# Attention over a graph in seven slices of 448 sources in place of eight of 400, the two slice buffers changing places between the layers

## The chip, the core and the metric

The kernel runs as one program on one core of a Trainium2 chip. A core has five engines with queues of their own: TensorE (PE: matmuls into PSUM), VectorE (DVE), ScalarE (ACT), GpSimd (POOL) and SyncE (SP), which here issues all DMAs. They meet only at semaphores. The metric is the time of one execution on the device in microseconds; less is better.

## What is computed

Four graph networks stand one behind the other as residual blocks on 3125 nodes of 128 features and 50,000 edges. The third is the one that the change touches, two layers of attention and an output product:

```python
def _attention(x, row, col, n_nodes):
    scores = jnp.sum(x[row] * x[col], axis=-1)
    scores = jax.nn.leaky_relu(scores, negative_slope=0.2)
    w = jax.nn.softmax(scores, axis=0)          # over all edges
    msgs = w[:, None] * x[col]
    return jax.ops.segment_sum(msgs, row, num_segments=n_nodes)

# _L2_gnn_ref: twice, with one head
h = jax.nn.relu(x @ W0 + b0);  x = _attention(h, src, dst, n)
h = jax.nn.relu(x @ W1 + b1);  x = _attention(h, src, dst, n)
return x @ W2 + b2

# around it
h = jnp.maximum(_layernorm(x, axis=-1), 0.0)
x = x + _L2_gnn_ref(h, edge_index, ...)
h = jnp.maximum(_layernorm(x, axis=-1), 0.0)
x = x + _L3_gnn_ref(h, edge_index, ...)         # two graph convolutions
```

All entries of h are at least 0, so the scores are too, and the leaky ReLU changes nothing.

## The kernel before

**The adjacency.** The edges are counted once into a dense matrix `A` of 3200 x 3200 numbers in fp16 (25 tiles of 128 destinations x 3200 sources, `TILES` and `NPAD`). Aggregation is then a matmul with `A`. It fills 160,000 of the bytes that each partition has. A copy with the sources as rows, `At`, stands in DRAM.

**The attention.** It doesn't need `A` itself, and its buffers lie over it (`carve`, L181 to L196). The sources are cut into `SLICES` slices of `SW` columns. For each slice there is a score buffer `Z[b]` (25 tiles x `SW`, fp32) and an edge buffer `Ab[b]` (the same in fp16), for b = 0 and 1, and a slice uses b = its number modulo 2. `Z[0]`, `Ab[0]` and the mask come first and end inside tile `EARLY` of the adjacency, `Z[1]` and `Ab[1]` end inside tile `NEXT`, and `XT`, which carries the features between layers, ends before tile `GONE`. Before, these are 10, 20 and 23.

For every slice and tile j:
- `scores` (L921): TensorE multiplies tile j of the transposed hidden state `HT` with the slice's columns of it, fp32, 128 x `SW` into one of five PSUM banks.
- `masked` (L1408): VectorE multiplies the scores by the mask (the edge counts clipped to 1 by `edges`, L1395, five tiles at once), writes `Z[b]` and keeps the row's peak.
- When all tiles are masked: `slice_peak`, `turn_peak` (L936), `slice_top`, `spread_top` (L940) and `slice_neg` bring the slice's peak to all partitions, going to and fro between VectorE and TensorE.
- `exps` (L693): ScalarE takes the exponential of all tiles, less the peak.
- `weights` (L1415): VectorE multiplies by the edge counts in `Ab[b]` and sums the rows.
- `weighted` (L931): TensorE multiplies tile j of `H` with `Z[b]` and accumulates over the 25 tiles; ScalarE copies the sum to `XT` (L695).

The order is written out by hand. One `step(c, b)` interleaves, on TensorE and on VectorE, the weighting of slice c with the scores and masks of slice c + 1, on TensorE with a lead of seven score products. The first slice of a layer has its scores alone, woven with the transposes of `HT` (L912), and the last has its weighting alone. At a layer's end each slice's sum is scaled by its share in the softmax (L1482, L1486), and L902 makes the next hidden state.

**Loads.** SyncE loads the edges of a slice in five transposing DMAs (L455) from `At` into `Ab[b]`. Each waits until `weights` has used the same five tiles of the slice two before it.

**After the attention.** The adjacency has to come back for the two convolutions. SyncE reads tiles 0 to `EARLY` (L472) once the last slice's masks and the last slice but one's sums are done, tiles `EARLY` to `NEXT` (L475) when all weighted products are done, and the rest up to `GONE` (L481) behind four of the stores of x (L482). GpSimd adds the identity to the tiles' diagonal blocks after each read (L553, semaphore `s_self`), and its program has the powers of the layer norm (`norm_power`, L521) between the second addition and the third. Those powers give VectorE the shift (L1030, L1031), ScalarE the ReLU (L596) and the fp16 split (L607), and TensorE the passes of the convolutions (L770).

Of the kernel before, what the change touches and what calls it, by code (L numbers as in the profile page):

```python
# [13 lines left out]
P = 128  # L14
# [46 lines left out]

SLICES = 8
SW = NPAD // SLICES
TURN_EVERY = 3
# [38 lines left out]
def build(nc, t, ctx):  # L103
# [35 lines left out]
    top = take(2)[0:1, 0:1]  # L139
    neg_top = take(SLICES)  # L140
    least = take(2)[:, 0:1]
    wts = take(SLICES)
    sums = take(SLICES)
    total = take(2)
    scale8 = take(SLICES)
    bcol = take(2)
# [225 lines left out]
    W = NPAD + P  # L372

    def diagonal(a, b):

        return Aflat[:, a * W:b * W].rearrange("p (t w) -> p t w", w=W)[:, :, 0:P]
# [8 lines left out]
    def _(sp):  # L385
# [61 lines left out]
        for l in range(2):  # L447
# [10 lines left out]
            with sp.Fori(0, SLICES // 2) as i:  # L458
                c = i * 2
                load(c, 0)  # L460
                load(c + 1, 1)
        sp.wait_ge(s_hls, SLICES)
        sp.wait_ge(s_hlv, SLICES)
        sp.wait_ge(s_xbb, 2 * BLOCKS)
# [35 lines left out]
    def _(pool):  # L500
# [47 lines left out]
        for w, (a, b) in enumerate(((0, EARLY), (EARLY, NEXT), (NEXT, GONE))):  # L548
            if w == 2:
                for c in range(BLOCKS):  # L550
                    norm_power(3, c)
            pool.wait_ge(s_back[w], 16)
            pool.tensor_tensor(diagonal(a, b), diagonal(a, b), ident16.unsqueeze(1).broadcast_to([P, b - a, P]),  # L553
                               ALU.add).then_inc(s_self, 1)

    @block.scalar
    def _(act):
# [115 lines left out]
        for l in range(2):  # L673
# [23 lines left out]
            with act.Fori(0, SLICES // 2) as i:  # L697
                c = i * 2
                exps(c, 0)
                exps(c + 1, 1)  # L700
            act.wait_ge(s_fs, 3 * l + 1)
# [7 lines left out]
    def _(pe):  # L709
# [182 lines left out]
        for l in range(2):  # L892
# [4 lines left out]
            for c in range(SLICES):  # L897
                k = SLICES * l + c
                if c >= 4:

                    pe.wait_ge(s_hlv if c % 2 else s_hls, SLICES // 2 * l + c // 2 - 1)
                pe.matmul(psum[:, c % 4, 0:SW], wmat[:, l, :], XT[:, c * SW:(c + 1) * SW], start=True, stop=True)\  # L902
                    .then_inc(s_hl, 1)
            pe.wait_ge(s_hls, SLICES // 2 * (l + 1))
            pe.wait_ge(s_hlv, SLICES // 2 * (l + 1))

# [53 lines left out]
            pe.wait_ge(s_hts, PIECES * (l + 1))  # L960
            with pe.Fori(0, (SLICES - 2) // 2) as i:
                c = i * 2
                step(c, 0)
                step(c + 1, 1)
            step(SLICES - 2, 0)
            turn_peak(SLICES - 1)
            spread_top(SLICES - 1)
            for j in range(TILES):
                weighted(SLICES - 1, 1, j)

# [19 lines left out]
    def _(dve):  # L990
# [289 lines left out]
        for first, tiles, of in ((0, 16, deg[0]), (16, 8, deg[1][:, 0:2, :]), (24, 1, deg[1][:, 2:3, 3:4])):  # L1280
# [7 lines left out]
                          ident16.unsqueeze(1).broadcast_to([P, TILES - 1, P]), ALU.add).then_inc(s_self, 1)  # L1288
        lastd = A[:, TILES - 1, (TILES - 1) * P:]
        dve.tensor_tensor(lastd, lastd, ident16, ALU.add).then_inc(s_self, 1)  # L1290

# [91 lines left out]
        dve.wait_ge(s_w, 16 * 18)  # L1383
        dve.wait_ge(s_agg, 2 * 4 * BLOCKS)
        for l in range(2):
            for c in range(1, SLICES, 2):
# [69 lines left out]
            for j in range(TILES):  # L1456
                if j % SBANKS == 0:
                    edges(0, 0, j)
                masked_waits(0, j)
                masked(0, j)  # L1460
            with dve.Fori(0, (SLICES - 2) // 2) as i:
                c = i * 2
                step(c, 0)
                step(c + 1, 1)
            step(SLICES - 2, 0)
            slice_peak(SLICES - 1)
            slice_top(SLICES - 1)
            slice_neg(SLICES - 1)
            for j in range(TILES):
                weights(SLICES - 1, 1, j)  # L1470
            slice_sum(SLICES - 1, 1)

# [61 lines left out]
```

## Time and profile before

| | |
|---|---|
| median of 3 runs | 1556.8 us (1555.15 to 1558.57) |
| the profiled execution | 1555.2 us, span 1553.4 us |
| TensorE busy | 1317.1 us, 85% of the span |
| VectorE busy | 1023.1 us, 66% |
| ScalarE busy | 534.9 us, 34% |
| GpSimd busy | 73.0 us, 5% |
| attention, first L902 to last scaling | about 766 to 1354 us |

The span runs from the first to the last instruction of the profiled execution; 1.8 us lie around it. Busy time is the time in which an engine executes, and a pipelined engine may show neighbours overlapping. The chain of work that ended last is followed back from the last instruction to whatever released it, and tells which of several busy engines a stage waits for. Times in the views are microseconds from the start of the span.

### The profile page before, as it was taken

What the parts mean: (1) busy time and instruction counts of PE and PEld (TensorE: products, weight loads), DVE (VectorE), ACT (ScalarE), POOL (GpSimd) and SP (SyncE); (2) the same over time, 40 slices, a digit from 0 to 9 for tenths busy, and PEclk for the clock granted to TensorE, in tenths of its full rate; (3) what the DMA queues carried; (4) which work ended last, traced back from release to release, by engine and by line L of the source; (5) the groups of instructions that cost most, each with busy time, mean ns of one, the idle gap of its engine ahead of it and who ended that gap; (6) DMA issues with size and microseconds to landing.
All of it is one profiled execution on the core that took longest, in us unless ns stands there. A gap on an engine that the chain in (4) does not pass through costs nothing.

```text
span 1553.4 us, 21998 instructions
## 1 busy us (share of the span) xinstructions
PE 1317.1 (85%) x6097; PEld 757.1 (49%) x6097; DVE 1023.1 (66%) x3309; ACT 534.9 (34%) x990; POOL 73.0 (5%) x64
## 2 busy tenths in 40 slices
PE   1766767688895979989599999998999999759797
PEld 1221111156554757657355555555555555447575
DVE  8899888844554342344388878885888888653422
ACT  6455767632225010010343334452344433330100
POOL 5000000001112000000200000000000000020000
PEclk9997555589998989989799999999999999879899
DMA  2000000033540000010614333350333332750010
GB/s 52 1 0 1 1 1 1 0 137 123 194 173 19 0 0 1 0 43 0 136 30 80 79 80 67 66 112 22 67 67 80 76 73 44 315 213 0 20 40 24
DMA packets 196337, 94.72 MB, mean 61 GB/s; under 512 B 165048, under 2 KB 189855, under 8 KB 196255
## 3 DMA queue, kind: packets, MB, share of 16 engines
q1 hardware_dynamic: 196254, 93.82, 22.4%
q8 instruction: 27, 0.44, 0.1%
q14 instruction: 56, 0.45, 0.1%
HBM read 27.49 MB, written 25.36 MB: 34 GB/s over the span
## 4 chain that ended last, share of the span: by engine, by line
PE 69%; DVE 19%; issue 5%; DVEq 3%; ACT 3%; DMA 1%; SPq 0%; POOL 0%; ACTq 0%; POOLq 0%
PE psum L770 26%; PE psum L931 18%; PE psum L921 18%; DVE adjacency L1142 7%; DVE arena L1115 4%; PE psum L859 2%; DVEq L1142 2%; PE psum L788 1%; DVEq L1131 1%; PE psum L800 1%; PE psum L794 1%; PE psum L902 1%; DVE arena L1243 1%; DVE arena L1241 1%; ACT arena L626 1%
## 5 line engine op out<-in xcount | busy, mean ns | idle before, releaser
L770 PE MATMUL psum<-adjacency,arena 128*128 (+1 forms) x3000 | 438.6, 305 | 46.4 <-ACT arena L611 16.1
L770 PEld LDWEIGHTS psum<-adjacency,arena 128*128 128x128 f16 x3000 | 294.4, 100 | 180.1 <-issue 50.3
L921 PE MATMUL psum<-arena 128*128 (+1 forms) x800 | 319.6, 501 | 1.5 <-ACT arena L678 1.5
L931 PE MATMUL psum<-adjacency,arena 128*128 128x400 f32 x800 | 315.3, 503 | 3.5 <-DVE adjacency L1415 3.5
L726 PE MATMUL psum<-arena 125*128 125x500 f16 x400 | 190.9, 529 | 87.8 <-DVE arena L1115 80.6
L1415 DVE CUSTOM_DVE_ANT_0 adjacency<-adjacency 128x400 f32<-128x400 f32 x400 | 225.0, 572 | 17.1 <-ACT adjacency L693 6.9
L1408 DVE CUSTOM_DVE_ANT_0 adjacency<-adjacency,psum 128x400 f32<-128x400 f16 x400 | 225.6, 566 | 7.1 <-PE psum L921 4.5
L693 ACT ACTIVATE adjacency<-adjacency,arena 128x400 f32<-128x400 f32 x400 | 209.4, 614 | 46.4 <-DVE arena L1432 46.4
L931 PEld LDWEIGHTS psum<-adjacency,arena 128*128 128x128 f32 x800 | 152.0, 191 | 123.0 <-issue 6.0
L921 PEld LDWEIGHTS psum<-arena 128*128 128x128 f32 x800 | 147.5, 189 | 111.2 <-issue 3.4
L579 ACT ACTIVATE arena<-psum 128x500 f16<-128x500 f32 x276 | 161.8, 588 | 100.4 <-PE psum L726 50.8
L726 PEld LDWEIGHTS psum<-arena 125*128 125x128 f16 x400 | 45.4, 113 | 233.2 <-DVE arena L1115 209.4
L1115 DVE TENSOR_SCALAR arena<-arena 125x500 f16<-125x500 f16 x400 | 128.9, 344 | 23.2 <-issue 22.3
L1142 DVE TENSOR_TENSOR adjacency<-adjacency,arena 128x500 f16 x276 | 115.2, 417 | 9.5 <-ACT arena L579 6.7
L1308 DVE TENSOR_SCALAR arena<-psum 128x320 f32<-128x320 f32 x50 | 24.6, 492 | 138.2 <-PE psum L770 136.4
L607 ACT ACTIVATE arena<-arena 128x640 f16<-128x640 f32 x30 | 23.8, 804 | 234.0 <-DVE arena L1359 229.9
L695 ACT ACTIVATE adjacency<-psum 128x400 f32 x16 | 8.1, 504 | 261.0 <-PE psum L931 261.0
L1318 DVE TENSOR_TENSOR arena<-psum,arena 128x640 f32<-128x640 f32 x25 | 20.6, 825 | 94.2 <-PE psum L859 94.2
L626 ACT ACTIVATE arena<-psum,arena 128x128 f32<-128x128 f32 x100 | 37.7, 457 | 98.0 <-PE psum L794 98.0
L1395 DVE TENSOR_SCALAR adjacency<-adjacency 128x2000 f16<-128x2000 f16 x80 | 54.1, 676 | 0.9 <-issue 0.9
L1110 DVE TENSOR_TENSOR arena<-arena 125x512 f16<-125x512 f16 x100 | 41.8, 418 | 0.0
L1209 DVE SCALAR_TENSOR_TENSOR arena<-arena 128x640 f32<-128x640 f32 x30 | 25.9, 874 | 23.7 <-ACT arena L607 23.7
(160 smaller groups left out, 797.9 us busy)
## 6 DMA issues: line engine op xcount, KB each, us to landing
adjacency_by_src<-adjacency SPq DMA_DIRECT2D x5, 4000.0 KB, 12.7
adjacency<-adjacency_by_src SPq DMA_DIRECT2D x2, 8000.0 KB, 22.4
x_after_l<-arena SPq DMA_DIRECT2D x10, 320.0 KB, 4.8
arena<-x_after_l SPq DMA_DIRECT2D x10, 320.0 KB, 4.7
arena<-in_x SPq DMA_DIRECT2D x8, 320.0 KB
adjacency<-adjacency_by_src SPq DMA_DIRECT2D x1, 2400.0 KB, 10.9
adjacency<-adjacency_by_src SPq DMA_TRANSPOSE x80, 4.3
out<-arena SPq DMA_DIRECT2D x4, 320.0 KB
```

The lines of the kernel that those rows point to most:

```text
L579: act.activation(counts[:, u % COUNTS, :], psum[:, u % BANKS, 0:KEYS], ACT.Copy).then_inc(s_cnt, 1)
L626: last = act.activation(gel[:, k, :], psum[:, 6, k * P:(k + 1) * P], ACT.Gelu, bias=beta[:, k:k + 1], scale=gamma[:, k:k + 1])
L693: act.activation(Z[b][:, j, :], Z[b][:, j, :], ACT.Exp, bias=neg_top[:, ds(c, 1)]).then_inc(s_e, 1)
L726: pe.matmul(psum[:, u % BANKS, 0:KEYS], hot_slo[:, k % HOTS // GROUP, :, k % GROUP], hot_key[:, k % HOTS, :], start=(k == first), stop=(k ...
L770: last = pe.matmul(psum[:, bank, 0:HALF], parts[:, k, tt, :], A[:, tt, ds(c * BW + h * HALF, HALF)], start=start, stop=stop)
L921: pe.matmul(psum[:, j % SBANKS, 0:SW], HT[:, j * P:(j + 1) * P], HT[:, ds(c * SW, SW)], start=True, stop=True).then_inc(s_s, 1)
L931: pe.matmul(psum[:, 5 + b, 0:SW], H[:, j, :], Z[b][:, j, :], start=(j == 0), stop=(j == TILES - 1))\
L1115: return dve.tensor_scalar(hot_key[:, b, :], iota16[0:EC, :], keyT[:, ds(chunk, 1)], None, ALU.is_equal)
L1142: dve.tensor_tensor(win, win, counts[:, u % COUNTS, :].rearrange("p (t w) -> p t w", w=WIN), ALU.add).then_inc(s_acc, 1)
L1395: dve.tensor_scalar(mask[:, SBANKS * h:SBANKS * (h + 1), :], Ab[b][:, j:j + SBANKS, :], 1.0, None, ALU.min).then_inc(s_mask, 1)
L1408: dve.tensor_tensor_reduce(Z[b][:, j, :], mask[:, j % (2 * SBANKS), :], psum[:, j % SBANKS, 0:SW], 1.0, 0.0, ALU.mult, ALU.max, rowmax[:, ...
L1415: dve.tensor_tensor_reduce(Z[b][:, j, :], Z[b][:, j, :], Ab[b][:, j, :], 1.0, 0.0, ALU.mult, ALU.add, rowsum[:, b, j:j + 1]).then_inc(s_p, 1)
```

## The change

`SLICES` becomes 7 and `SW` 448, so the slices cover 3136 sources, which is enough for 3125 nodes; the last 64 columns of `HT` are set to zero once. With an odd number of slices, the slice buffer is chosen by (slice + layer) modulo 2. Layer 0 begins and ends with buffer 0, layer 1 begins and ends with buffer 1. All seven-slice loops now run three times over two slices with the last slice behind them, and the last step that stood unrolled behind the loop is gone. The even slices (4) and the odd (3) have thresholds of their own. `EARLY`, `NEXT` and `GONE` follow from the buffer sizes and become 11, 22 and 25, so the third addition of GpSimd now reaches the last diagonal block and is made in two parts.

```diff
-SLICES = 8
-SW = NPAD // SLICES
+SLICES = 7
+SW = 448
+EVENS = (SLICES + 1) // 2
+ODDS = SLICES // 2
...
+    last_diagonal = A[:, TILES - 1, (TILES - 1) * P:]
+
...
             with sp.Fori(0, SLICES // 2) as i:
                 c = i * 2
-                load(c, 0)
-                load(c + 1, 1)
-        sp.wait_ge(s_hls, SLICES)
-        sp.wait_ge(s_hlv, SLICES)
+                load(c, l)
+                load(c + 1, 1 - l)
+            load(SLICES - 1, l)
+        sp.wait_ge(s_hls, 2 * EVENS)
+        sp.wait_ge(s_hlv, 2 * ODDS)
...
             pool.wait_ge(s_back[w], 16)
+            if b == TILES:
+                b -= 1
+                pool.tensor_tensor(last_diagonal, last_diagonal, ident16, ALU.add)
             pool.tensor_tensor(diagonal(a, b), diagonal(a, b), ident16.unsqueeze(1).broadcast_to([P, b - a, P]),
                                ALU.add).then_inc(s_self, 1)
...
             with act.Fori(0, SLICES // 2) as i:
                 c = i * 2
-                exps(c, 0)
-                exps(c + 1, 1)
+                exps(c, l)
+                exps(c + 1, 1 - l)
+            exps(SLICES - 1, l)
...
-                    pe.wait_ge(s_hlv if c % 2 else s_hls, SLICES // 2 * l + c // 2 - 1)
+                    if c % 2:
+                        pe.wait_ge(s_hlv, ODDS * l + c // 2 - 1)
+                    else:
+                        pe.wait_ge(s_hls, EVENS * l + c // 2 - 1)
...
-            with pe.Fori(0, (SLICES - 2) // 2) as i:
+            with pe.Fori(0, SLICES // 2) as i:
                 c = i * 2
-                step(c, 0)
-                step(c + 1, 1)
-            step(SLICES - 2, 0)
+                step(c, l)
+                step(c + 1, 1 - l)
             turn_peak(SLICES - 1)
             spread_top(SLICES - 1)
             for j in range(TILES):
-                weighted(SLICES - 1, 1, j)
+                weighted(SLICES - 1, l, j)
...
+        dve.memset(HT[:, SLICES * SW:], 0.0)
...
             for j in range(TILES):
                 if j % SBANKS == 0:
-                    edges(0, 0, j)
+                    edges(0, l, j)
                 masked_waits(0, j)
-                masked(0, j)
-            with dve.Fori(0, (SLICES - 2) // 2) as i:
+                masked(l, j)
+            with dve.Fori(0, SLICES // 2) as i:
                 c = i * 2
-                step(c, 0)
-                step(c + 1, 1)
-            step(SLICES - 2, 0)
+                step(c, l)
+                step(c + 1, 1 - l)
```

TensorE at the end of the attention's second layer, before: behind the loop (L961) stands a step of its own, whose score (L921) and weighted (L931) products alternate; the piece shows its head and the last slice's end, L936 and L940 being the peak's two small products and L972 the sums'. The names are those of the memories.

```order
L961 REGISTER_ALU
L961 COMPARE_AND_BRANCH
L921 MATMUL psum<-arena 128x400 x2
L936 MATMUL psum<-arena 1x128
L921 MATMUL psum<-arena 128x400 x2
L940 MATMUL psum<-arena 128x1
L921 MATMUL psum<-arena 128x400 x3
L931 MATMUL psum<-adjacency,arena 128x400
```

The same place after the change, where the numbers of the lines have moved (weighted is L943, the peak's products L948 and L952):

```order
L973 REGISTER_ALU
L973 COMPARE_AND_BRANCH
L948 MATMUL psum<-arena 1x128
L952 MATMUL psum<-arena 128x1
L943 MATMUL psum<-adjacency,arena 128x448 x25
L983 MATMUL psum<-arena 128x7
L991 MATMUL psum<-arena,adjacency 128x128 x25
```

The last slice's 25 weighted products now follow the loop directly; one step of 50 products is gone.

SyncE's queue at the end of the attention, before (the three reads of the adjacency are the rows of 3200 columns):

```order
L466 DMA arena<-in_L_gnn_W 128x128
L467 DMA arena<-in_L_gnn_b 128x128
L472 DMA adjacency<-adjacency_by_src 128x10x3200
L475 DMA adjacency<-adjacency_by_src 128x10x3200
L482 DMA x_after_l<-arena 128x5x128 x4
L481 DMA adjacency<-adjacency_by_src 128x3x3200
L482 DMA x_after_l<-arena 128x5x128
```

and after:

```order
L471 DMA arena<-in_L_gnn_W 128x128
L472 DMA arena<-in_L_gnn_b 128x128
L477 DMA adjacency<-adjacency_by_src 128x11x3200
L480 DMA adjacency<-adjacency_by_src 128x11x3200
L487 DMA x_after_l<-arena 128x5x128 x4
L486 DMA adjacency<-adjacency_by_src 128x3x3200
L487 DMA x_after_l<-arena 128x5x128
```

The order stays; the first and the second read have 11 tiles each in place of 10.

GpSimd's last instructions, before (the additions of the identity and, between them, the powers of the norm):

```order
L538 TENSOR_TENSOR arena<-arena 128x25
L521 TENSOR_TENSOR arena<-arena 128x5 x6
L546 TENSOR_TENSOR arena<-arena 128x640 x5
L553 TENSOR_TENSOR adjacency<-adjacency,arena 128x10x128 x2
L521 TENSOR_TENSOR arena<-arena 128x5 x5
L553 TENSOR_TENSOR adjacency<-adjacency,arena 128x3x128
```

and after:

```order
L543 TENSOR_TENSOR arena<-arena 128x25
L526 TENSOR_TENSOR arena<-arena 128x5 x6
L551 TENSOR_TENSOR arena<-arena 128x640 x5
L561 TENSOR_TENSOR adjacency<-adjacency,arena 128x11x128 x2
L526 TENSOR_TENSOR arena<-arena 128x5 x5
L560 TENSOR_TENSOR adjacency<-adjacency,arena 128x128
L561 TENSOR_TENSOR adjacency<-adjacency,arena 128x2x128
```

Two additions are a tile larger, the third is split in two, and the powers keep their place behind the second.

## Rows read from the trace of the kernel before

**Rows 1.** The page, parts 1 and 2: busy us and share; granted clock in tenths.

```profile
PE 1317.1 (85%) x6097; PEld 757.1 (49%) x6097; DVE 1023.1 (66%) x3309; ACT 534.9 (34%) x990; POOL 73.0 (5%) x64
...
PEclk9997555589998989989799999999999999879899
```

**Rows 2.** The page, part 5, costliest groups: busy us, mean ns, idle before.

```profile
L921 PE MATMUL psum<-arena 128*128 (+1 forms) x800 | 319.6, 501 | 1.5 <-ACT arena L678 1.5
L931 PE MATMUL psum<-adjacency,arena 128*128 128x400 f32 x800 | 315.3, 503 | 3.5 <-DVE adjacency L1415 3.5
...
L1415 DVE CUSTOM_DVE_ANT_0 adjacency<-adjacency 128x400 f32<-128x400 f32 x400 | 225.0, 572 | 17.1 <-ACT adjacency L693 6.9
L1408 DVE CUSTOM_DVE_ANT_0 adjacency<-adjacency,psum 128x400 f32<-128x400 f16 x400 | 225.6, 566 | 7.1 <-PE psum L921 4.5
L693 ACT ACTIVATE adjacency<-adjacency,arena 128x400 f32<-128x400 f32 x400 | 209.4, 614 | 46.4 <-DVE arena L1432 46.4
...
L1395 DVE TENSOR_SCALAR adjacency<-adjacency 128x2000 f16<-128x2000 f16 x80 | 54.1, 676 | 0.9 <-issue 0.9
```

**Rows 3.** Chain that ended last, attention: start us, length us, work, instructions.

```profile
1072.47 2.02 PE psum L921 x6
...
1116.61 4.70 PE psum L931 x14
...
1150.85 4.70 PE psum L931 x14
```

**Rows 4.** Views of two lines' matmuls: duration in ns, least, median and most.

```profile
L921 PE MATMUL psum<-arena x800: 497/499/603, 774.3 to 1321.4; 128*128 x120, 128*128 128x400 f32 x40
...
L788 PE MATMUL psum<-arena x50: 590/592/697, 332.8 to 468.5; 128*128 128x512 f32 x50
```

**Rows 5.** Timeline of VectorE inside a step: start us, length us, operation.

```profile
804.22 0.57 DVE L1415 CUSTOM_DVE_ANT_0 adjacency<-adjacency 128x400 f32<-128x400 f32 x1
...
804.71 0.57 DVE L1408 CUSTOM_DVE_ANT_0 adjacency<-adjacency,psum 128x400 f32<-128x400 f16 x1
```

**Rows 6.** The same chain, end of layer 0 and of layer 1.

```profile
1056.37 2.80 DVE adjacency L1486 x8
...
1321.93 4.70 PE psum L931 x14
...
1329.22 18.74 PE psum L931 x50
```

**Rows 7.** Timeline of SyncE, GpSimd, VectorE and the chain after the last slice.

```profile
1326.66 0.40 SPq L472 DMA_DIRECT2D adjacency<-adjacency_by_src  x1
1347.97 0.39 SPq L475 DMA_DIRECT2D adjacency<-adjacency_by_src  x1
...
1370.81 0.80 SPq L481 DMA_DIRECT2D adjacency<-adjacency_by_src  x1
...
1348.74 2.60 POOL L553 TENSOR_TENSOR adjacency<-adjacency,arena 128x1280 f16<-128x1280 f16 x1 [577.09 <-DMA adjacency<-adjacency_by_src]
1370.90 2.60 POOL L553 TENSOR_TENSOR adjacency<-adjacency,arena 128x1280 f16<-128x1280 f16 x1 [19.56 <-DMA adjacency<-adjacency_by_src]
1373.45 5.71 POOL L521 TENSOR_TENSOR arena<-arena 128x5 f32<-128x5 f32 x5
...
1056.10 0.23 DVE L1482 TENSOR_SCALAR arena<-arena 128x8 f32<-128x8 f32 x1
...
1349.34 2.03 DVE L1482 TENSOR_SCALAR arena<-arena 128x8 f32<-128x8 f32 x1
...
1369.68 0.16 DVE L1019 TENSOR_SCALAR arena<-arena 128x5 f32<-128x5 f32 x1
...
1379.75 15.79 PE psum L770 x100
```

**Rows 8.** Busy time by stretch, its last three numbers granted clock, DMA share, GB/s.

```profile
1330.00:1340.00 10.00, 10.00 (x27) 5.51 (x26) 10.00 (x41) 10.00 (x21) 0.00 (x0) 0.86 1.02 426
...
1348.00:1349.00 1.00, 0.06 (x1) 0.00 (x0) 0.07 (x1) 0.69 (x2) 0.26 (x1) 1.00 0.00 0
```

More of the change, by code:

```diff
@@ L139, in build @@
     top = take(2)[0:1, 0:1]
-    neg_top = take(SLICES)
+    neg_top = take(SLICES + 1)[:, 0:SLICES]
     least = take(2)[:, 0:1]
-    wts = take(SLICES)
-    sums = take(SLICES)
+    wts = take(SLICES + 1)[:, 0:SLICES]
+    sums = take(SLICES + 1)[:, 0:SLICES]
     total = take(2)
-    scale8 = take(SLICES)
+    scale8 = take(SLICES + 1)[:, 0:SLICES]
     bcol = take(2)
@@ L899, in _ @@
                 if c >= 4:
-                    pe.wait_ge(s_hlv if c % 2 else s_hls, SLICES // 2 * l + c // 2 - 1)
+                    if c % 2:
+                        pe.wait_ge(s_hlv, ODDS * l + c // 2 - 1)
+                    else:
+                        pe.wait_ge(s_hls, EVENS * l + c // 2 - 1)
                 pe.matmul(psum[:, c % 4, 0:SW], wmat[:, l, :], XT[:, c * SW:(c + 1) * SW], start=True, stop=True)\
                     .then_inc(s_hl, 1)
-            pe.wait_ge(s_hls, SLICES // 2 * (l + 1))
-            pe.wait_ge(s_hlv, SLICES // 2 * (l + 1))
+            pe.wait_ge(s_hls, EVENS * (l + 1))
+            pe.wait_ge(s_hlv, ODDS * (l + 1))
             def turned(n):
@@ L1288, in _ @@
                           ident16.unsqueeze(1).broadcast_to([P, TILES - 1, P]), ALU.add).then_inc(s_self, 1)
-        lastd = A[:, TILES - 1, (TILES - 1) * P:]
-        dve.tensor_tensor(lastd, lastd, ident16, ALU.add).then_inc(s_self, 1)
+        dve.tensor_tensor(last_diagonal, last_diagonal, ident16, ALU.add).then_inc(s_self, 1)
         passes = [0]
@@ L1469, in _ @@
             for j in range(TILES):
-                weights(SLICES - 1, 1, j)
-            slice_sum(SLICES - 1, 1)
+                weights(SLICES - 1, l, j)
+            slice_sum(SLICES - 1, l)
             dve.wait_ge(s_nt, SLICES * (l + 1))
```

## The prediction

> **What bounds the kernel now.** I read the profile in this order. First the busy shares and the clock row: TensorE is busy 85% of the span, and in the 2.4 GHz stretches of the attention (slices 20 to 34 of the clock row) it is granted nearly full speed [rows 1]. The reader should not stop there, since the share is a mean over stages. Second, the costliest groups: the two products of the attention, the scores and the weighted sums, together hold 635 us of TensorE, with 1.5 and 3.5 us of idle time ahead of them; the two VectorE groups of 225 us each and ScalarE's 209 us stand beside them [rows 2]. Their counts say what an instruction is: 400 score products (8 slices of 25 tiles, two layers) are 800 matmul instructions, so one fp32 product is two. Third, the chain of work that ended last, inside the attention: it runs through products nearly everywhere. Seven products in a row take 4.70 us, 0.672 us each, and the same piece returns after 34.24 us, which is one step (25 weighted products of a slice and 25 score products of the next): 50 x 0.672 = 33.6 us and 0.64 us for the two small products in which the slice's peak is turned and spread [rows 3]. Three score products of the first slice of a layer take 2.02 us, the same 0.672 each. So TensorE sets the pace of steps and first slices.
>
> **What a wider product costs.** The duration of one fp32 matmul is 499 ns at 400 columns and 592 ns at 512 [rows 4]: 93 ns for 112 columns, 0.83 ns a column, and two instructions to a product. 48 more columns are 2 x 48 x 0.83 = 80 ns, so a product of 448 takes 0.752 us. That is the ratio of the columns, 1.12: almost nothing of the 0.672 is fixed. Bounds: no growth at all (0.672) is excluded by the row at 512; growth by more than the columns is seen nowhere.
>
> **Steps.** Before, a layer has 7 steps of 34.24 us, 239.7 us. After, it has 6 of 50 x 0.752 + 0.64 = 38.24 us, 229.4 us. The 0.64 is kept, because it is made of products and reductions whose size does not change. Per layer -10.2 us. This is two gains in one: 3136 source columns in place of 3200, and one handover fewer.
>
> **Cover in the steps.** VectorE must stay under 1.504 us per tile pair (two products). Its masking and its weighting start 0.49 us apart [rows 5], and one clipping of the edges per five tiles takes 0.68 us [rows 2] and, with the 0.16 us of wait behind it, costs 0.83 us: 2 x 0.493 + 0.83 / 5 = 1.15 us against TensorE's 1.344. The 48 columns cost it about 50 ns an operation at one element a nanosecond (its 566 ns for 400 elements give 1.4 ns as the dearest reading, 68 ns), and the clipping at most 0.10 us: 2 x 0.543 + 0.90 / 5 = 1.27 us, 1.30 us by the dearest reading. ScalarE's exponentials (614 ns) need one in 1.504 us. Both stay hidden with the same share of slack. The transposing loads become 70 of 573 KB for 80 of 512 KB; five are needed in 38 us, and a slice is loaded a whole step ahead. The swap of the two buffers between the layers keeps alternation across the layer boundary, where an odd number of slices would break it: the first load of layer 1 waits, as before, for the last slice but one of layer 0. I cost it at nothing; if the load of that slice came late, a first slice would wait, and the cover is one whole last slice (about 20 us).
>
> **First and last slice of a layer.** The first slice is 25 score products with nothing to overlap them, so it grows by 25 x 0.080 = 2.0 us. The last slice is 25 weighted products: 18.74 us in the chain for 50 instructions, against 16.8 at 0.672 [rows 6]. The 1.9 us above that stand at its start, where the clock fell after 2.6 us with almost no work: over the 10 us from 1330 the granted clock is 0.86 [rows 8], so near 3 us of them at the lower level of 1.2 GHz. It is a loss per stretch of time and stays. So +2.0 us here as well. The wait ahead of it holds one exponential and one weighting of the wider tile, +0.1. The eight hidden-state products lose 64 columns (2 x 64 x 0.83 = -0.1 us), and the scaling of the result, 2.80 us for 8 pieces of 400, becomes 7 pieces of 448 (0.35 to 0.375 each, 2.63 us), -0.17 [rows 6]. The memset of 64 columns on VectorE lies under the first products: nothing.
>
> **Layer 0 in all:** -10.2 + 2.0 + 2.0 + 0.1 - 0.1 - 0.2 = -6.4 us.
>
> **Layer 1 up to its last slice:** -10.2 + 2.0 - 0.1 = -8.3 us.
>
> **The tail is where the change costs.** The slice buffers lie over the adjacency, which is read back for the last two graph layers. I follow one path [rows 7]. At 1326.66 the first read starts (10 tiles); at 1347.97, when the last weighted product is done, the second (10 tiles). It lands at about 1370.9, where GpSimd adds the diagonal (2.60 us), and only then, in GpSimd's own order, do the five powers of the layer norm run, although VectorE had left the last of their inputs by 1369.84. Powers, shift, ReLU and split follow, and TensorE begins the next pass at 1379.75. The second read therefore gates, not the norm. Wider slices push the cuts to 11, 11 and 3 tiles. A tile is 128 x 3200 x 2 bytes = 0.819 MB, and the first read runs at 426 GB/s [rows 8]: 1.92 us a tile. Relative to the start of the last slice, the second read is issued 2.1 us later, takes 1.92 us more, and the addition grows from 10 to 11 tiles, 0.26 us: +4.3 us. The first read gets its tile for nothing: its data end over 1 us before the second's begin (a microsecond at 0 GB/s [rows 8]), and its 1.92 us more are met by the 2.1 us by which the second is issued later. The third read keeps its 3 tiles (22 to 24 in place of 20 to 22); the extra addition of one tile, some 0.3 us, is covered: the third read is issued at 1370.81, its three tiles are 5.8 us of data, and TensorE, which takes 15.79 us for the 25 tiles of its first block [rows 7], comes to tile 20 only at about 1392.4 (after the change to tile 22). In all the tail gives back more than a quarter of the gain.
>
> A page rule bears on the term of 1.92 us. The row shows 426 GB/s from DRAM. The Trainium skill ("DMA: Bandwidth & Descriptors", section "Where 436 GB/s comes from") says that for HBM to SBUF the HBM side, about 358 GB/s, binds; by that figure a tile would be an estimated 2.3 us and the time 0.4 us longer. The trace does not agree with that figure, and the sum goes by the rows.
>
> A second one bears on the addition. VectorE's small TENSOR_SCALAR at L1482 took 2.03 us in layer 1, ending with GpSimd's addition, and 0.23 us in layer 0, where none ran [rows 7]. The Trainium skill ("SBUF — State Buffer", section "SBUF: two separate sides") calls the port pair of these two engines an exclusive lock, held for a whole instruction; the trace agrees. After the change both start at nearly the same offset again, so VectorE would be held some 0.3 us longer. Both readings give the same time, for that chain has 3.6 us to spare at the powers (1373.45 against 1369.84).
>
> **Sum.** -6.4 - 8.3 + 4.3 = -10.4 us. Against the profiled execution (1555.2 us, of it 1553.4 span): 1544.8. The median of the three runs is 1556.8, 1.6 above it, so the forecast on that scale is 1546.4 us.
>
> **Rivals.**
> (a) The read grows twice. If the first read's data are not out before the second's begin, the second also waits for the first's extra tile: +1.9 us, 1548.3. For it: the margin is little over 1 us, and the stores of x share the engines. Against: issue and data both move by the same 2 us. Chance 0.10.
> (b) The read is hidden. If powers and read change their order by the norm's later arrival, or the read's extra tile costs nothing, the tail gives back only the 2.1 us of the wider last slice: 1544.2. Against: GpSimd's program order, which the change leaves. Chance 0.10.
> (c) VectorE becomes the pace, the case that ends slower. Its place is the step, its price 12 steps x 25 = 300 tile pairs, so 3 us for each 0.01 us of excess. From 1.504 us a pair it decides, and at 1.504 + 10.4 / 300 = 1.54 the whole gain is gone; 1.56 gives some +6 us, 1563. For it: the mask operation reads PSUM and slice buffers that now start elsewhere in memory, and 1.15 of 1.344 is not a wide margin. Against: it would have to grow by 35% for 12% more elements. Chance 0.05.
> (d) The change does not do what it says: the layer boundary is broken by the odd count, and layer 1 begins only when its first slice is loaded late. Its five loads are 2.87 MB, 6.7 us at 426 GB/s, and an estimated 10 with the gaps between five DMAs: 1556, no change. Chance 0.02.
>
> **How the numbers follow.** Forecast 0.73, (a) 0.10, (b) 0.10, (c) 0.05, (d) 0.02. A measurement of this kernel can tell about 0.2%, 3.1 us, from no change. All of the first three lie below 1553.7, so faster 0.93, within 0.02, slower 0.05. The range takes in (a) and (b) and, on each side, the 1 us by which a median of such runs wanders: 1543.0 to 1549.6.
>
> **What would show it.** In the profile after: seven weighted products in about 5.26 us and a period of 38.2 us (if 38.2 holds but VectorE's idle time at the steps vanishes, (c) is near); the last slices at 20.7 us; the first read landing about 24 us after its issue, the second 24.9; TensorE's next pass beginning 57.4 us after the last slice's start, before 53.1; the passes behind it unchanged. A step of over 39 us, or a second read over 27 us, would make the prediction wrong.

## The result, and the profile after

The changed kernel takes 1544.9 us (median of 3 runs, 1544.3 to 1545.7), the kernel before 1556.8: ratio 0.9924, 95% interval 0.9901 to 0.9946. Timed again, beside 29 runs of before, it took 1545.3 against 1557.9, ratio 0.9919 (0.9906 to 0.9932), a gain of 12.6 us (10.6 to 14.6). The forecast was 10.4 us and 1546.4 us. Direction, mechanism and range held. The size came out 1.5 to 2.2 us small, and what that is made of is only partly settled below.

In the lists below, scores are L933 (before L921), weighted sums L943 (L931), masking L1419 (L1408), weighting L1426 (L1415), exponentials L701 (L693), the clipping L1406 (L1395) and the passes of the convolutions L779 (L770).

The costliest groups of the attention after the change, from the page (count, busy us, mean ns, idle before and its releaser), beside [rows 2]:

```profile
L933 PE MATMUL psum<-arena 128*128 (+1 forms) x700 | 307.1, 541 | 1.5 <-ACT arena L686 1.5
L943 PE MATMUL psum<-adjacency,arena 128*128 128x448 f32 x700 | 300.2, 538 | 3.4 <-DVE adjacency L1426 3.4
...
L1426 DVE CUSTOM_DVE_ANT_0 adjacency<-adjacency 128x448 f32<-128x448 f32 x350 | 213.7, 622 | 18.6 <-PE psum L933 9.1
L1419 DVE CUSTOM_DVE_ANT_0 adjacency<-adjacency,psum 128x448 f32<-128x448 f16 x350 | 214.5, 616 | 10.4 <-PE psum L933 6.2
L701 ACT ACTIVATE adjacency<-adjacency,arena 128x448 f32<-128x448 f32 x350 | 197.3, 654 | 44.4 <-DVE arena L1443 44.4
...
L1406 DVE TENSOR_SCALAR adjacency<-adjacency 128x2240 f16<-128x2240 f16 x70 | 51.7, 739 | 0.0
```

There are 700 matmul instructions a group in place of 800. VectorE's two groups cost 50 ns more an operation and ScalarE's 40 ns; the clipping went from 676 to 739 ns. The idle time ahead of TensorE's products stayed at 1.5 and 3.4 us: nothing that got longer came out from under its cover.

The chain that ended last (start, length, work), beside [rows 3, 6, 7]:

```profile
1068.73 2.26 PE psum L933 x6
...
1117.82 5.26 PE psum L943 x14
...
1156.03 5.26 PE psum L943 x14
...
1308.83 5.26 PE psum L943 x14
1316.66 19.04 PE psum L943 x50
...
1370.51 15.31 PE psum L779 x100
```

Seven products take 5.26 us, so 0.751 us each, and the step returns after 38.21 us. The last slice, begun at 1316.66, took 19.04 us, hardly more than the 18.74 before, where I had expected 20.7. The next pass starts at 1370.51, 56.6 us after the last peak was turned (1313.93); before it was 53.3.

SyncE and GpSimd after the last slice, beside [rows 7]:

```profile
1314.12 0.40 SPq L477 DMA_DIRECT2D adjacency<-adjacency_by_src  x1
1335.72 0.39 SPq L480 DMA_DIRECT2D adjacency<-adjacency_by_src  x1
...
1338.27 2.93 POOL L561 TENSOR_TENSOR adjacency<-adjacency,arena 128x1408 f16<-128x1408 f16 x1 [564.24 <-DMA adjacency<-adjacency_by_src]
1361.42 2.84 POOL L561 TENSOR_TENSOR adjacency<-adjacency,arena 128x1408 f16<-128x1408 f16 x1 [20.22 <-DMA adjacency<-adjacency_by_src]
1364.22 5.71 POOL L526 TENSOR_TENSOR arena<-arena 128x5 f32<-128x5 f32 x5
1372.10 0.75 POOL L560 TENSOR_TENSOR adjacency<-adjacency,arena 128x128 f16<-128x128 f16 x1 [2.17 <-DMA adjacency<-adjacency_by_src]
1372.81 0.91 POOL L561 TENSOR_TENSOR adjacency<-adjacency,arena 128x256 f16<-128x256 f16 x1
```

The order is as before: first read, addition, second read, addition, and only then the five powers. The first read, issued at 1314.12, lands at 1338.2 (24.1 us), the second, issued at 1335.72, at 1361.3 (25.6 us; before 22.9). The first addition took 2.93 us and the second 2.84 (before 2.60 each).

Where the clock stood and how fast the reads ran (columns as in [rows 8]):

```profile
1317.00:1327.00 10.00, 10.00 (x28) 5.05 (x27) 10.00 (x37) 10.00 (x19) 0.00 (x0) 1.00 1.01 424
...
1347.00:1359.00 12.00, 3.79 (x30) 3.22 (x28) 10.80 (x62) 0.00 (x0) 0.00 (x0) 0.76 1.01 414
1359.00:1361.30 2.30, 0.00 (x0) 0.00 (x0) 0.00 (x0) 0.00 (x0) 0.00 (x0) 0.50 1.09 335
```

In the ten microseconds from just after the last slice's start the granted clock stayed at 1.00; before, the ten from the same point had 0.86 [rows 8]. The second read runs at 414 GB/s until 1359 and, with the stores of x in the queue, at 335 in the 2.3 us that are left until it lands.

### Where the time went, stage by stage

Two traces of each kernel, all from the rows of TensorE (L902, L936 and L770 before; L914, L948 and L779 after). Us:

| stage | before | before, again | after | after, again | mean change | forecast |
|---|---|---|---|---|---|---|
| up to the first hidden product | 766.3 | 768.3 | 768.7 | 768.5 | +1.3 | 0 |
| layer 0 of the attention | 292.9 | 292.9 | 285.3 | 286.4 | -7.0 | -6.4 |
| layer 1 up to its last peak | 267.3 | 267.3 | 259.9 | 258.8 | -7.9 | -8.3 |
| last peak to the next pass | 53.3 | 54.1 | 56.6 | 59.0 | +4.1 | +4.3 |
| the rest | 173.6 | 173.0 | 172.6 | 172.3 | -0.9 | 0 |
| span | 1553.4 | 1555.5 | 1543.1 | 1545.0 | -10.4 | -10.4 |

The step is exact to 0.01 us in all four traces. What wanders, by up to 2.5 us each, is the stages in which TensorE comes out of a wait. One of these waits is followed by the hidden-state products at the head of layer 1 (L902 before, L914 after), here in the chains of before, of after and of after, again:

```profile
1059.21 7.33 PE psum L902 x16
```

```profile
1054.00 8.36 PE psum L914 x14
```

```profile
1054.87 7.19 PE psum L914 x14
```

They took longest in the trace in which layer 0's last slice had kept its clock. Over all 14 traces of this study, those products took 7.2 to 7.3 us in three of the four in which layer 0's last slice started slowly (8.3 in the fourth), and 7.8 to 8.4 us in nine of the ten others (7.1 in the tenth). So a fall that is spared at the last slice mostly comes some 23 us later and takes back 0.5 to 1.2 of the 1.7 us.

### The profile page after: what moved, and what is told of

The parts are those of the page before. It is cut to its first block, busy times and chain, and to the rows that moved or that the text cites. A ratio compares the mean times of both kernels' runs of the same rounds, so it can differ in the third digit from the quotient of the medians.

```text
span 1543.1 us, 21160 instructions
## 1 busy us (share of the span) xinstructions
PE 1302.9 (84%) x5887; PEld 718.0 (47%) x5887; DVE 1005.0 (65%) x3088; ACT 522.3 (34%) x938; POOL 74.2 (5%) x65
## 4 chain that ended last, share of the span: by engine, by line
PE 69%; DVE 19%; issue 5%; ACT 3%; DVEq 3%; DMA 1%; SPq 0%; POOL 0%; ACTq 0%; POOLq 0%
PE psum L779 26%; PE psum L933 17%; PE psum L943 17%; DVE adjacency L1153 7%; DVE arena L1126 4%; PE psum L868 2%; DVEq L1153 2%; PE psum L797 1%; DVEq L1142 1%; PE psum L914 1%; PE psum L803 1%; PE psum L809 1%; DVE arena L1254 1%; DVE arena L1252 1%; ACT arena L634 1%
## 5 line engine op out<-in xcount | busy, mean ns | idle before, releaser
L779 PE MATMUL psum<-adjacency,arena 128*128 (+1 forms) x3000 | 439.2, 305 | 48.8 <-issue 17.9
L779 PEld LDWEIGHTS psum<-adjacency,arena 128*128 128x128 f16 x3000 | 294.8, 100 | 183.1 <-issue 53.2
L933 PE MATMUL psum<-arena 128*128 (+1 forms) x700 | 307.1, 541 | 1.5 <-ACT arena L686 1.5
L943 PE MATMUL psum<-adjacency,arena 128*128 128x448 f32 x700 | 300.2, 538 | 3.4 <-DVE adjacency L1426 3.4
L1426 DVE CUSTOM_DVE_ANT_0 adjacency<-adjacency 128x448 f32<-128x448 f32 x350 | 213.7, 622 | 18.6 <-PE psum L933 9.1
L1419 DVE CUSTOM_DVE_ANT_0 adjacency<-adjacency,psum 128x448 f32<-128x448 f16 x350 | 214.5, 616 | 10.4 <-PE psum L933 6.2
L701 ACT ACTIVATE adjacency<-adjacency,arena 128x448 f32<-128x448 f32 x350 | 197.3, 654 | 44.4 <-DVE arena L1443 44.4
L943 PEld LDWEIGHTS psum<-adjacency,arena 128*128 128x128 f32 x700 | 132.2, 189 | 133.6 <-issue 112.5
L933 PEld LDWEIGHTS psum<-arena 128*128 128x128 f32 x700 | 129.0, 189 | 123.1 <-issue 108.4
L703 ACT ACTIVATE adjacency<-psum 128x448 f32 (+1 forms) x14 | 7.6, 543 | 256.4 <-PE psum L943 256.4
L1328 DVE TENSOR_TENSOR arena<-psum,arena 128x640 f32<-128x640 f32 x25 | 20.6, 825 | 94.2 <-PE psum L868 94.2
L1406 DVE TENSOR_SCALAR adjacency<-adjacency 128x2240 f16<-128x2240 f16 x70 | 51.7, 739 | 0.0
## 6 DMA issues: line engine op xcount, KB each, us to landing
adjacency<-adjacency_by_src SPq DMA_DIRECT2D x2, 8800.0 KB, 24.9
```

Of the source, the lines that this page charges most:

```text
L701: act.activation(Z[b][:, j, :], Z[b][:, j, :], ACT.Exp, bias=neg_top[:, ds(c, 1)]).then_inc(s_e, 1)
L779: last = pe.matmul(psum[:, bank, 0:HALF], parts[:, k, tt, :], A[:, tt, ds(c * BW + h * HALF, HALF)], start=start, stop=stop)
L933: pe.matmul(psum[:, j % SBANKS, 0:SW], HT[:, j * P:(j + 1) * P], HT[:, ds(c * SW, SW)], start=True, stop=True).then_inc(s_s, 1)
L943: pe.matmul(psum[:, 5 + b, 0:SW], H[:, j, :], Z[b][:, j, :], start=(j == 0), stop=(j == TILES - 1))\
L1406: dve.tensor_scalar(mask[:, SBANKS * h:SBANKS * (h + 1), :], Ab[b][:, j:j + SBANKS, :], 1.0, None, ALU.min).then_inc(s_mask, 1)
L1419: dve.tensor_tensor_reduce(Z[b][:, j, :], mask[:, j % (2 * SBANKS), :], psum[:, j % SBANKS, 0:SW], 1.0, 0.0, ALU.mult, ALU.max, rowmax[:, ...
```

## The experiments

Ratios are to the kernel before, run on the same chip beside each; 0.2% is 3.1 us. Gains in us are worked out from the ratio unless said otherwise; the medians differ from it by up to 2.3 us, and where that matters both are given.

### The kernel before and the changed kernel once more

> The kernel before, unchanged, for a second trace. Its ratio to itself must be 1.000 within 0.2%. Question: is the loss of 1.9 us at the start of each layer's last slice (25 weighted products in 18.5 and 18.7 us instead of 16.8) a habit of this kernel or chance of one execution? Theory 'handover': TensorE's granted clock falls each time after the 2.6 us without work, so both last slices again take 18.4 to 18.8 us. Rival 'chance': one or both take 16.8 to 17.2 us. The stages ahead of the attention should begin and end within 2.5 us of the first trace.

> The changed kernel, unchanged, timed more closely and traced again. Forecast for the ratio from the first three runs 0.9924, so 1544 to 1547 us. Theory 'chance': in this trace at least one last slice again shows the slower start (20.5 us for 25 products) or the second read is issued at another offset, and the time is then nearer to the forecast of 1546.4. Theory 'wider products keep the clock': both last slices take 19.0 us again, as in the first trace.

Before, again: ratio 0.9992 (0.9981 to 1.0003), last slices 18.51 and 18.73 us. After, again: 0.9919. Its last slices took 20.74 us in both layers, where the first trace has 19.04 twice. The chain at the last slice of layer 1, and the same ten microseconds as above (third number from the right the clock, there 1.00):

```profile
1308.53 5.26 PE psum L943 x14
...
1316.36 20.74 PE psum L943 x50
```

```profile
1317.00:1327.00 10.00, 10.00 (x23) 4.84 (x23) 10.00 (x37) 10.00 (x19) 0.00 (x0) 0.83 1.01 422
```

The same program, the same wait of 2.7 us, and this time the clock fell: 20.74 - 19.04 = 1.7 us. So my 20.7 us for the last slice was right for one execution and wrong for the other. "Wider products keep the clock" is refuted.

### The tail's part alone

```diff
+    carve(11 * NPAD // 2 - cut[0])
     EARLY = cut[0] * 2 // NPAD
...
+    carve(22 * NPAD // 2 - cut[0])
     NEXT = cut[0] * 2 // NPAD
...
```

> The kernel before with eight slices of 400, but its buffers padded so that the three reads of the adjacency have 11, 11 and 3 tiles as in the changed kernel, and the last diagonal block is added apart: the tail's part of the change alone. My theory, the second read gates the norm's powers and so the next pass: the 22 tiles now are read back to back, since the second is issued at 21.3 us while the first needs 24, so the second read takes 22.9 + 2 x 1.92 less the gap of about 1.1 us, 25.6 us, the addition 0.26 more, and the kernel +3.0 us (+2.2 to +4.1), 1559.8. Rival, the read is hidden behind the norm: 0. Rival, only bytes of the second read count: +2.2.

GpSimd after the last slice (last peak turned at 1327.89, second read issued at 1349.40):

```profile
1352.43 3.07 POOL L558 TENSOR_TENSOR adjacency<-adjacency,arena 128x1408 f16<-128x1408 f16 x1 [578.61 <-DMA adjacency<-adjacency_by_src]
1374.44 2.84 POOL L558 TENSOR_TENSOR adjacency<-adjacency,arena 128x1408 f16<-128x1408 f16 x1 [18.94 <-DMA adjacency<-adjacency_by_src]
1377.24 5.71 POOL L523 TENSOR_TENSOR arena<-arena 128x5 f32<-128x5 f32 x5
```

Ratio 1.0017 (1.0006 to 1.0028), +2.6 us (0.9 to 4.4). The first read takes 24.3 us here and the second 25.0. The forecast of 3.0 lies inside and 0 is excluded; 2.2, the rival that counts only the second read's own bytes, can't be told from 3.0. In the trace the next pass begins 55.7 us after the last peak, where the two traces of before have 53.3 and 54.1. The larger reads alone cost some 2 to 2.6 us (the medians give 1.9), with slices, steps and everything else as before. In the whole change it comes on top that the last slice itself is longer.

### The columns alone

Eight slices, but of 392 columns instead of 400, so that they cover the same 3136 sources; loads stay 400 wide (`LW`).

```diff
-SW = NPAD // SLICES
+SW = 392
+LW = 400
...
-mask[:, SBANKS * h:SBANKS * (h + 1), :], Ab[b][:, j:j + SBANKS, :], 1.0
+mask[:, SBANKS * h:SBANKS * (h + 1), :], Ab[b][:, j:j + SBANKS, 0:SW], 1.0
```

> Eight slices of 392 columns (3136 sources like the changed kernel) with the number of slices, the buffers, the width of the loads and the reads of 10, 10 and 3 tiles as before: the saved columns alone. If the product's time goes by columns, 0.672 us becomes 0.659, 800 products save 10.7 us and the kernel takes 1546.1. If most of the gain came from the slice that is gone (handovers and fixed costs), this kernel saves under 4 us, 1553 or more. The outputs are complete.

It gained nothing: 1.0001 (0.9989 to 1.0013). By the letter of the expectation the rival had won. The page and the chain say otherwise:

```profile
L1398 DVE TENSOR_SCALAR adjacency<-adjacency 128x1960 f16<-128x1960 f16 x80 | 93.6, 1169 | 0.0
```

```profile
829.84 1.58 PE psum L933 x4
...
864.37 2.76 issue
867.77 1.40 PE psum L923 x4
...
898.98 1.58 PE psum L933 x4
```

The clipping now reads 392 of every 400 columns, five rows that no longer join, and takes 1169 ns where 2000 elements in one piece took 676. Which part of the new layout costs it (the break between the rows, their odd number, or the 392 written in one piece) these runs don't separate. VectorE falls behind, and at the loop's turn its wait (2.76 us of "issue") is no longer covered by TensorE's seven products. Two steps take 69.1 us (829.84 to 898.98), 34.6 each, instead of the 33.6 that the products make. The run had changed two things, so I took the second away.

```diff
-    mask = carve(SBANKS * SW).bitcast(FP16).rearrange("p (b n) -> p b n", b=2 * SBANKS)
+    mask = carve(SBANKS * LW).bitcast(FP16).rearrange("p (b n) -> p b n", b=2 * SBANKS)
...
-mask[:, j % (2 * SBANKS), :], psum
+mask[:, j % (2 * SBANKS), 0:SW], psum
```

> Eight slices of 392 columns with the clipping of the edges left at its full contiguous 400 columns, since the run with clipping of 392 of 400 took 1169 ns instead of 676 for it and lost the gain. Loads, reads and number of slices as before. If the lost gain was VectorE's slower clipping, steps now last 33.6 to 33.7 us (34.22 before) and the kernel saves 9 to 11 us, 1547 to 1549. Rival: columns aren't what is paid in the steps, the steps stay above 34.0 us and the time at 1556 or more. The outputs are complete.

```profile
L1398 DVE TENSOR_SCALAR adjacency<-adjacency 128x2000 f16<-128x2000 f16 x80 | 54.1, 676 | 0.0
```

```profile
823.60 4.61 PE psum L933 x14
...
857.20 4.61 PE psum L933 x14
...
890.73 4.61 PE psum L933 x14
```

Clipping 676 ns again, steps 33.57 us, ratio 0.9919 (0.9905 to 0.9933), -12.6 us (-11.7 by the medians), where I had expected 9 to 11. That is the whole gain of the change within the intervals (that the two ratios agree to the fourth digit is luck), without a slice fewer and without larger reads. So what pays are the 64 columns that are never computed. What is left of the change, two handovers of 0.64 us fewer against larger reads at 2 to 2.6 us, is too small for these intervals. The pair also measures VectorE's cover: 0.49 us more on one operation in five tiles cost all of it.

### Does the second read gate the next pass?

```diff
         for w, (a, b) in enumerate(((0, EARLY), (EARLY, NEXT), (NEXT, GONE))):
-            if w == 2:
+            if w == 1:
                 for c in range(BLOCKS):
                     norm_power(3, c)
             pool.wait_ge(s_back[w], 16)
```

> The changed kernel with one move in GpSimd's program: the five powers of the layer norm stand before the wait for the second read of the adjacency instead of behind it. My theory, the second read gates the next pass only through that order: TensorE starts the pass some 49.5 us after the last peak is turned instead of 56.6 to 59.0, tile 11 (needed 7 us later) is there by then, and the kernel gains 7 to 9 us over the changed one, 1536 to 1538. Rival, something else holds the pass (data of tile 0, the stores, the split): no gain, 1545.

GpSimd and the chain in this run of the changed kernel:

```profile
1338.55 2.84 POOL L561 TENSOR_TENSOR adjacency<-adjacency,arena 128x1408 f16<-128x1408 f16 x1 [563.76 <-DMA adjacency<-adjacency_by_src]
1349.49 1.17 POOL L526 TENSOR_TENSOR arena<-arena 128x5 f32<-128x5 f32 x1 [8.11 <-DVE arena L1030]
...
1359.80 1.17 POOL L526 TENSOR_TENSOR arena<-arena 128x5 f32<-128x5 f32 x1 [1.41 <-DVE arena L1030]
1364.35 3.03 POOL L561 TENSOR_TENSOR adjacency<-adjacency,arena 128x1408 f16<-128x1408 f16 x1 [3.38 <-DMA adjacency<-adjacency_by_src]
```

```profile
1357.88 7.00 issue
1364.88 15.99 PE psum L779 x100
```

The first power now runs at 1349.49, as soon as VectorE has its input, and the pass begins at 1364.88, while the second read's addition is still running: 50.5 us after the last peak instead of 56.6 and 59.0. Ratio 0.9875 (0.9858 to 0.9893), 1540.3 us. The chain ahead of it is VectorE's norm and 7.0 us that it can give to nobody ("issue"), in which the last power (1359.80), ScalarE's ReLU and the split run. The theory holds: the read gates only because the powers stand behind it. I had expected 49.5 us and 1536 to 1538.

With the read off the chain, something else comes onto it: GpSimd's first addition holds VectorE up in its scaling (L1492 takes 2.25 us in this chain, 0.24 in layer 0 of the first trace).

> The kernel before with the five powers ahead of the wait for the second read. If the read gates there too, TensorE starts the pass 5 us after the last norm input, 48 to 49.5 us after the last peak instead of 53.3 to 54.1, and the kernel gains 4 to 6 us, 1552 to 1553. Beside the run with the same move on the changed kernel (1540.3) it gives the value of seven slices where the tail's reads don't gate: forecast -12.6 us, against -10.4 where they do.

The same move on the kernel before: 0.9965 (0.9951 to 0.9978), 1551.4 us, pass 48.5 us after the last peak. The seven slices are then worth 0.9875 / 0.9965 = 0.9910, 14.1 us (by the two intervals 10.6 to 17.4), against 12.6 us where the reads gate. The sign is the forecast one, but the difference of 1.5 us is not told by these runs, and by the medians it is 11.7 us, the other way.

> Eight slices of 392 columns, clipping at 400 wide, and the powers ahead of the second read. Forecast: -12.6 us of the columns (measured) and -4.8 us of the move, 1540. If seven slices are worth more than eight narrow ones once the reads don't gate (one handover of 0.64 us less in each layer), the changed kernel with the same move stays 1 to 2 us ahead; if not, they are equal.

Eight of 392 with the move: 0.9898 (0.9883 to 0.9913), 1541.0 us. It is level with the changed kernel and the move within the intervals; its pass begins 47.1 us after the last peak.

### What the idle handover costs

Extra products, whose results nobody uses, while TensorE waits for the last slice's first weighted tile: three on the kernel before, two on the changed one.

```diff
             spread_top(SLICES - 1)
+            for j in range(3):
+                pe.matmul(psum[:, j, 0:SW], HT[:, j * P:(j + 1) * P], HT[:, 0:SW], start=True, stop=True)
```

> The kernel before with three extra score products into free banks after the last peak of each layer has been spread, so that TensorE works 2.0 of the 2.1 us in which it waits for the first weighted tile. Their results are used by nobody. Theory 'handover', the granted clock falls because of that idle time: the last slices take 16.8 to 17.1 us instead of 18.5 and 18.7, and the kernel gains about 2.5 us less 0.6 for the extra products, 1556. Rival 'chance', the fall comes whatever stands there: last slices of 16.8 and of 18.7 mixed as before, kernel 0 to +0.6 us.

> The changed kernel with two extra score products (1.5 us) in the same place, their results used by nobody. Theory 'handover': last slices 18.8 us in both layers, never 20.7, and the time at the lower end of the changed kernel's runs, 1544. Rival 'chance': some last slice still takes 20.7 us, no gain.

The chain at the last slice of layer 1 in the first of the two:

```profile
1331.90 16.81 PE psum L931 x50
```

Its last slices take 16.81 us in both layers (16.95 from the start of the first weighted product, which overlaps the filler) in place of 18.5 to 18.7, those of the second run 19.05 and 19.04. In all traces of this study there are 22 last slices without the filler, of which 10 start slow (18.4 to 18.7, or 20.7 us with 448 columns), and 6 with it, none of which does. With chances of 12 in 22 six in a row would come about once in forty, and once in twenty if the 10 in 28 are dealt out at random. So that the fall needs the idle wait is likely, but not beyond doubt. With the wait it doesn't come each time: 6 of 8 last slices with 400 columns, 3 of 8 with 448, 1 of 6 with 392. What decides it the traces don't tell.

On the time of the whole kernel the filler does little: 0.9993 (0.9982 to 1.0004) and 0.9905 (0.9888 to 0.9921), against 1.0 and 0.9919. Neither is told from no gain. The traces show where the 1.7 us go. In layer 0 the hidden-state products behind the slice are slower, 8.14 us instead of 7.33. In layer 1 of the kernel before the second read is issued 1.4 us sooner, 20.1 us after the last peak, but lands 44.7 us after it, as in the two traces without the filler (44.4 and 45.1), and the read gates.

> The changed kernel with the powers ahead of the second read and two extra score products at the handover to the last slice (results used by nobody). Forecast: last slices 19.0 us in both layers, pass 4 at 49 us after the last peak, and 1 to 2 us less than with the powers alone, 1538.5 to 1539.5. Rival, the extra products bring nothing that a measurement tells: 1540.3 again.

Both together: 0.9883 (0.9868 to 0.9898), 1537.6 us, runs from 1532.3 to 1541.2. Last slices 19.0 us, the pass 46.9 us after the last peak in the trace, 3.7 sooner than with the move alone: 1.7 us are the clock, and 2.0 that GpSimd's first addition now comes only as VectorE ends its scaling. This run and the one with the move alone (0.9875) are level all the same. Either is 6 to 7 us ahead of the changed kernel (5 to 8 by the medians) and 18 to 20 ahead of the kernel before (17 to 19).

### The swap of the buffers undone

Both layers begin with buffer 0; the loads of layer 1 wait for all weightings of layer 0, VectorE's first masks there for all its weighted products, and the first read for the last weighted product.

```diff
-                load(c, l)
-                load(c + 1, 1 - l)
-            load(SLICES - 1, l)
+                load(c, 0)
+                load(c + 1, 1)
+            load(SLICES - 1, 0)
...
+            if l:
+                sp.wait_ge(s_p, TILES * (SLICES + 2))
...
-        sp.wait_ge(s_pv, TILES * (2 * SLICES + 1))
+        sp.wait_ge(s_pv, TILES * (2 * SLICES + 2))
```

> The changed kernel without the swap: in both layers the even slices use buffer 0, so that slice 6 of layer 0 and slice 0 of layer 1 share it, and the last slice of layer 1 stands in the buffer that the first read overwrites. The loads of layer 1 wait for all weightings of layer 0 and the first read for the last weighted product. My theory: the layer boundary costs little (the loads start some 6 us before the last weighted product and 14 us before they are needed; 0 to 2 us), the tail much: both reads now follow the last slice, 22 tiles at 1.92 us, so the second lands some 44 us after it instead of 25 and the kernel takes +18 to +20 us over the changed one, 1563 to 1566, slower than before. Rival: the boundary is the dear part, with TensorE waiting over 5 us at the first slice of layer 1.

The chain behind the last slice:

```profile
1319.82 19.05 PE psum L945 x50
...
1339.33 46.37 DMA adjacency<-adjacency_by_src
1385.77 2.84 POOL adjacency L563
...
1394.86 5.23 PE psum L781 x19
```

Ratio 1.0055 (1.0040 to 1.0071), 1565.9 us, 20.6 above the changed kernel. Layer 0 takes 285.4 us, the same as with the swap (285.3), and the first score product of layer 1 comes 9.1 us behind its first hidden-state product in both, so the boundary costs nothing; layer 1's steps lost 0.25 us at each turn of the loop. The pass begins 77.8 us after the last peak instead of 57, because 22 tiles are read behind the last slice: the chain has 46.4 us of DMA on it. The swap is worth those 20 us, and it earns them in the tail, by leaving the last slice in the buffer that the second read overwrites.

## Why the prediction held, and where it was off

- **TensorE paces the steps.** Right: 0.751 us a product (0.752) and 38.21 us a step (38.24). The 0.64 us of a handover stayed.
- **VectorE and ScalarE stay hidden.** Right, by the idle times. The two runs of 392 show how near the edge is: rival (c) happened to a neighbour of this kernel, by 0.49 us in five tiles.
- **First slice +2.0.** Right: from the first score product of layer 1 to the end of the second one of slice 1, 27 products, the chain has 23.32 us, before 21.13; 27 x 0.080 is 2.16.
- **Last slice +2.0 with the slow start kept.** Half right. I had read two slow starts in one trace and made a constant of them. In the four traces of the two kernels as they are they came in 4 of 4 last slices before and in 2 of 4 after. This is the mis-sized term: 20.7 us forecast, 19.04 or 20.74 measured.
- **Hidden-state products -0.1.** Those of layer 1 took 8.36 us in the first trace and 7.19 in the second, before 7.33: +1.0 or -0.1, by where the clock stood. I had left the clock out of this term.
- **Tail +4.3.** The mechanism and the sum were right (+4.1 in the mean), its parts not. The second read took 25.6 us (and 26.4 in the second trace) where 24.9 was forecast. The gap of a microsecond between the reads went when the slice held its clock: 391 GB/s ran through the two microseconds from 1336, the condition of rival (a). But this isn't what made the read long: of six traces with reads of 11 tiles behind one another, the two that kept the gap have second reads of 26.4 us, the four without it 25.0 to 26.0. What differs is the end. The last 3.5 us ahead of the landing, before, after and after, again:

```profile
1367.30:1370.80 3.50, 0.00 (x0) 0.00 (x0) 2.54 (x15) 0.00 (x0) 0.00 (x0) 0.50 1.04 364
```

```profile
1357.80:1361.30 3.50, 0.00 (x0) 0.00 (x0) 0.45 (x6) 0.00 (x0) 0.00 (x0) 0.50 1.06 352
```

```profile
1360.00:1363.50 3.50, 0.00 (x0) 0.00 (x0) 0.00 (x0) 0.00 (x0) 0.00 (x0) 0.50 1.01 309
```

  Stores of x stand in the queue in all three. No run took them away, so what lowers the rate, and how much of the 0.7 and 1.5 us it explains, stays open.
- **The read gates, not the norm.** Right, shown by moving the powers.
- **The second exclusive wait of VectorE.** GpSimd's addition again fell on VectorE: in the first trace of after on the scaling of the slices (5.22 us, in layer 0 2.64), in the second on the small operation ahead of it (2.20 us, as L1482 before). It cost nothing, as said, as long as the read gates; with the powers moved it stood on the chain.
- **The size.** By spans of two traces the change is -10.4 us, by medians -11.9 and -12.6 (10.6 to 14.6). The forecast lies just outside the closer interval. Slow starts that come less often in the timed runs of the changed kernel could make part of it. Two of them together are worth less than 3.4 us, for the hidden-state products give some back: between the two traces of after, one without and one with both, the two layers and the way to the next pass differ by 2.4 us. The timed runs have no rows, so this is argued and not shown.

## What to carry to other kernels

Where TensorE paces a stage, look for columns that it needn't compute: cutting 3200 to 3136 was the gain, and eight narrow slices brought as much as seven wide ones. When buffers lie over data that must come back, follow the size of the cuts into the reads, and look at what is queued behind the waiting instruction; here five small powers stood behind a read that they didn't need, and moving them brought 5 to 7 us more. A wait in one trace is one draw: before a slow start goes into a sum as a constant, it should be seen in a second trace, and what stands behind it should be looked at too, for a clock that is kept in one place may be lost in the next.

## What the runs showed that I had not expected

- A clipping of fp16 values over 5 x 392 of 400 columns took 1169 ns, over 2000 in one piece 676 ns: 2% fewer elements and 73% more time, once the rows no longer join; which part of the layout does it wasn't tested.
- VectorE stands 2.8 to 3.3 us at each turn of its loop, with nothing that it waits for in the profile. In the changed kernel:

```profile
875.57 0.18 DVE L1435 TENSOR_REDUCE arena<-adjacency 128x1 f32<-128x25 f32 x1 [2.93 <-issue]
```

  It lies under TensorE's seven weighted products (5.26 us) and is free only so long as VectorE arrives there in time.
- The granted clock after the same wait of 2.7 us fell in 10 of 22 last slices and stayed in 12, between executions of one program and within one execution. Where it stayed in layer 0, the next products mostly ran slower, so a part of the 1.7 us was put off and not saved.
- The first stage, which the change doesn't touch, ended at 766.2 to 769.4 us in all traces but one (771.0): single spans differ by a quarter of the effect from this alone, and the stage table is worth more than the difference of two spans.
